# Moving the last weight pieces of batch 0 behind later keys, and reordering the late down products of batch 3

### Which function is being tuned?

```python
def qdq(x):                                    # int8 fake quantisation along the last axis
    s = max(max(abs(x), -1) / 127, 1e-8)
    return clip(round(x / s), -127, 127) * s
def xattn(x, cond):                            # 16 heads of 32
    q = qdq(x) @ qdq(wq).T + bq
    k, v = split(cond @ wkv.T + bkv, 2, axis=-1)
    o = softmax(q @ k.T / sqrt(32)) @ v        # per head
    return qdq(o) @ qdq(wp).T + bp
def ffn(x):                                    # 512 -> 1536 -> 512, weights rounded to fp8 e4m3
    fuse = silu(x @ e4m3(gate_w) * gate_scale) * (x @ e4m3(up_w) * up_scale)
    return fuse @ e4m3(down_w) * down_scale
x = x + tanh(g_xattn[0]) * xattn(layernorm(x), ctx_2048)
x = x + tanh(g_ffn[0]) * ffn(layernorm(x))
```

### Which lines change?

In batch 0 the magnitudes of the last four weight pieces were taken two ahead of the last value tile (V7) and two behind the low part of K0; now two are taken behind K3 and two behind K5. In batch 3 the twelve steps of LATE3 are split: seven (14 matmuls) stand behind the last projection PROJ3, and five behind LATE2; the last four steps of LATE2 move behind X2H01. VectorE takes up LATE2 after the low parts of the first half and the second half's normalisation, where it did so before them. Two banks of the order change with it. Nothing is added to the work or taken from it.

```diff
--- before.py
+++ after.py
@@ -133,10 +133,12 @@
 
 
 
+
 HALF = N // 2
-CHAIN_LATE = (CHAIN_LAST[0:5] + ["LATE1", "OQH0", "PROJ0", "PROJ1", "OQH1", "PROJ2", "PROJ3", "LATE2",
-                                 "X2H00", "X2H01", "LATE3"])
-LATE2_BEHIND = {"OQH0": range(0, 4), "OQH1": range(4, 8), "LATE2": range(8, FT)}
+CHAIN_LATE = (CHAIN_LAST[0:5] + ["LATE1", "OQH0", "PROJ0", "PROJ1", "OQH1", "PROJ2", "PROJ3",
+                                 "X2H00", "X2H01", "LATE2", "LATE3"])
+LATE_BEHIND = {"OQH0": (2, range(0, 4)), "OQH1": (2, range(4, 8)), "PROJ3": (3, range(0, 7)),
+               "LATE1": (1, range(FT)), "LATE2": (2, range(8, FT)), "LATE3": (3, range(7, FT))}
 X2_BEHIND = 2
 LAST_SEQ = (CHAIN_LATE + [f"GU{n}" for n in range(2 * X2_BEHIND)] + ["X2H10", "X2H11"]
             + [f"GU{n}" for n in range(2 * X2_BEHIND, 4 * FT)] + DOWN_SEQ)
@@ -146,7 +148,7 @@
 D_BANK = [{n: k % 8 if k < len(CHAIN) else FREE_RING[(k - len(CHAIN) + 2) % 4] for k, n in enumerate(seq)}
           for seq in D_SEQ[:B - 1]]
 
-_banks = (0, 1, 2, 3, 4, 5, 7, 0, 1, 2, 3, 4, 6, 5, 7, 0)
+_banks = (0, 1, 2, 3, 4, 5, 7, 0, 1, 2, 3, 4, 5, 7, 6, 0)
 D_BANK.append({n: _banks[k] if k < len(_banks) else (k + 1) % 8 for k, n in enumerate(D_SEQ[B - 1])})
 
 
@@ -1431,11 +1433,11 @@
                         ins.then_inc(x2_ready, 1)
                     first_residual(3)
                     half_moments(x_last, halves[1], x1_steps)
-                    down_tile(b - 1, 2, b, "LATE2")
                     x2_low(0)
                     dve.wait_ge(rstd_ready, variance_of_x2(b) + 1)
                     for ins in normalised(x2, x_last, halves[1]):
                         ins.then_inc(x2_ready, 1)
+                    down_tile(b - 1, 2, b, "LATE2")
                     down_tile(b - 1, 3, b, "LATE3")
                 else:
                     for t in range(NT):
@@ -1455,7 +1457,6 @@
                     dve.wait_ge(rstd_ready, variance_of_x2(b))
                     for ins in normalised(x2, xres):
                         ins.then_inc(x2_ready, 1)
-                    late_magnitudes(2)
                     next_v(7)
 
                 def beside(name):
@@ -1482,7 +1483,7 @@
                             key_difference(b + 1, 0)
                         beside(f"K{n}")
                         k_low(b + 1, n, d_bank(b, f"K{n}"), d_free)
-                        late_magnitudes(2 * (n == 0))
+                        late_magnitudes(2 * (n in (3, 5)))
 
                 for i in gates(b):
                     name = f"GU{2 * i + 1}"
@@ -1868,12 +1869,12 @@
                         continue
                     ahead = [lambda part=part: [maxima(b + 1, s) for s in part] for part in AHEAD[b].get(name, [])]
 
-                    if name != "LATE2":
+                    if name not in ("LATE2", "LATE3"):
                         bank_free(b, name)
                     if last and kind == "DOWN" and n == NT - 1:
                         released(b, f"DOWN{NT - 3}")
                     if kind == "LATE":
-                        for i in LATE2_BEHIND[name] if n == 2 else range(FT):
+                        for i in LATE_BEHIND[name][1]:
                             mm = down_step(b - 1, out, n, i)
                         mm.then_inc(d_full, 1)
                     elif kind == "OQH":
@@ -1882,7 +1883,7 @@
                                                        for t in range(2 * n, 2 * n + 2)], d_full)
                         if n == 0:
                             bank_free(b, "LATE2")
-                        for i in LATE2_BEHIND[name]:
+                        for i in LATE_BEHIND[name][1]:
                             down_step(b - 1, bank(d_bank(b, "LATE2")), 2, i)
                     elif kind == "X2H":
                         h, p = divmod(n, 10)
@@ -1910,6 +1911,10 @@
                         elif last:
                             pe.wait_ge(oqt_copied, b * CT + n // 2 + 1)
                         pair(out, [(oqT[:, k, n * P:(n + 1) * P], wpT[:, k, :]) for k in range(CT)], d_full)
+                        if last and n == NT - 1:
+                            bank_free(b, "LATE3")
+                            for i in LATE_BEHIND[name][1]:
+                                down_step(b - 1, bank(d_bank(b, "LATE3")), 3, i)
                     elif kind == "SX":
                         pe.wait_ge(diag_ready, (b + 2) * NT)
                         scales_product(out, d_full)
```

### Where does the old version spend its time?

One profiled execution on the slowest core, in us unless ns is written; L12 is line 12 of the kernel. 1 busy time (PEld: TensorE's weight loads), 2 busy tenths in 40 slices (PEclk: granted clock), 3 DMA queues, 4 the chain that ended last, 5 costly groups with the idle time before them and its releaser, 6 DMA issues.

```text
span 890.2 us, 14133 instructions
## 1 busy us (share of the span) xinstructions
PE 855.0 (96%) x5188; PEld 334.5 (38%) x5188; DVE 674.1 (76%) x1307; ACT 563.1 (63%) x771; POOL 256.3 (29%) x254
## 2 busy tenths in 40 slices
PE   7989999999899999899999999999999999999998
PEld 3432222354333322235433332225433322224984
DVE  5978967979766778878876768986967778779322
ACT  5758987752466569783555649885356779972440
POOL 1337767872257300020017700002002210011340
PEclk9999999999999999999999999999999999999999
DMA  9335334221111332200211143300010024200001
GB/s 322 124 92 151 89 112 112 83 83 44 47 46 39 101 108 60 48 1 1 48 30 48 38 120 91 76 5 1 15 39 1 1 52 113 57 1 25 14 1 48
DMA packets 37317, 55.32 MB, mean 62 GB/s; under 512 B 9024, under 2 KB 15488, under 8 KB 37248
## 3 DMA queue, kind: packets, MB, share of 16 engines
q1 hardware_dynamic: 35328, 48.13, 19.0%
q0 software_dynamic: 1920, 6.29, 2.4%
HBM read 31.21 MB, written 4.19 MB: 40 GB/s over the span
## 4 chain that ended last, share of the span: by engine, by line
PE 74%; DVE 11%; ACT 7%; issue 6%; DMA 0%; SPq 0%; ACTq 0%; DVEq 0%
PE ps L1552 37%; PE ps L1753 8%; PE ps L1716 8%; PE ps L1733 8%; ACT r L946 5%; PE ps L1688 4%; DVE acc L1236 4%; PE ps L1747 3%; PE ps L1536 2%; PE ps L1784 1%; PE ps L1761 1%; DVE kst L1211 1%; PE ps L1643 1%; DVE r L1211 0%; DVE q_reg L1178 0%
## 5 line engine op out<-in xcount | busy, mean ns | idle before, releaser
L946 ACT ACTIVATE r<-ps 128x1024 f32<-128x1024 f32 (+1 forms) x300 | 253.3, 902 | 54.2 <-PE ps L1716 51.7
L1211 DVE CUSTOM_DVE_ANT_0 kst<-ps,kst 128x512 f32<-128x512 f32 x192 | 124.5, 685 | 30.3 <-PE ps L1688 29.0
L1716 PE MATMUL ps<-qst,kst 97*128 97x512 f16 x512 | 137.1, 382 | 3.5 <-DVE acc L1316 1.8
L1733 PE MATMUL ps<-r,vv 128*32 128x512 f32 x1024 | 136.4, 604 | 3.4 <-ACT r L946 3.2
L1236 DVE TENSOR_TENSOR acc<-acc,r 128x1024 f32<-128x1024 f32 x120 | 138.7, 1216 | 0.0
L896 ACT ACTIVATE kst<-ps 128x1024 f32<-128x1024 f32 x96 | 98.1, 1022 | 54.2 <-PE ps L1621 53.9
L1552 PE MATMUL ps<-xs,w_up 128*128 128x512 f16 (+1 forms) x480 | 93.3, 337 | 0.0
L1552 PE MATMUL ps<-xs,w_gate 128*128 128x512 f16 (+1 forms) x480 | 93.2, 337 | 0.0
L1716 PEld LDWEIGHTS ps<-qst,kst 97*128 97x128 f16 x512 | 40.4, 97 | 139.3 <-ACT r L946 89.4
L1021 ACT ACTIVATE qst<-ps,gs_c 128x512 f32<-128x512 f32 (+1 forms) x60 | 36.1, 601 | 67.1 <-PE ps L1552 67.1
L1496 DVE SCALAR_TENSOR_TENSOR xq<-ps,us_c,qst 128x512 f32<-128x512 f32 (+1 forms) x60 | 38.6, 643 | 45.5 <-PE ps L1552 45.5
(11 more groups left out here) (204 smaller groups left out, 1399.0 us busy)
## 6 DMA issues: line engine op xcount, KB each, us to landing
kst<-k_reg SPq DMA_DIRECT2D x192, 64.0 KB
qst<-q_reg SPq DMA_DIRECT2D x192, 32.0 KB
xs<-in_x SPq DMA_DIRECT2D x4, 1024.0 KB, 6.9
cf<-in_ctxT POOLq DMA_DIRECT2D x16, 256.0 KB, 3.4
xres<-in_x SPq DMA_DIRECT2D x3, 1024.0 KB, 5.2
out<-xres SPq DMA_DIRECT2D x12, 256.0 KB, 2.0
acc<-in_down_w SPq DMA_DIRECT2D x10, 256.0 KB, 2.7
acc<-in_ctxT POOLq DMA_DIRECT2D x8, 256.0 KB, 3.3
```

The lines of the kernel that those rows point to most:

```text
L946: nc.scalar.activation(prob[:, s:s + heads, :], ps[:, first_bank:first_bank + heads, :], ACT.Exp, scale=SCALE).then_inc(exp_done, 1)
L1211: ins = nc.vector.tensor_tensor_reduce(kept(b, n)[:, k, :], bank(PAIR + k), kept(b, n)[:, k, :], 1.0, -3.0e38, ALU.add, ALU.max, mx[:, g % ...
L1716: mm = nc.tensor.matmul(bank(first_bank + k), kst[0:97, g % 2, j + k, t * P:(t + 1) * P], qst[0:97, g % 2, j + k, :], start=True, stop=True)
L1733: mm = nc.tensor.matmul(ps[j * DH:(j + 1) * DH, O_BANK, :], vv[:, t, h * DH:(h + 1) * DH], prob[:, p_slot(b, u, j), :], start=(t == 0), st ...
```

### How fast was the old version?

| | |
|---|---|
| timed, median of 3 | 893.6 us |
| profiled execution, its own time | 892.01 us |
| span of its profile | 890.2 us |
| TensorE (matmul) busy | 855.0 us, 96% |
| VectorE busy | 674.1 us, 76% |
| ScalarE busy | 563.1 us, 63% |
| GpSimd busy | 256.3 us, 29% |
| granted TensorE clock | 1.0 of full speed |
| chain that ended last, by engine | PE 74%, DVE 11%, ACT 7%, issue 6% |

### Faster or slower?

The edit hardly moved the run time (-0.34%).

The changed kernel takes 889.41 us (median of 5 runs, 889.03 to 889.50), the kernel before 893.58 us (median of 5, 890.72 to 894.18). The ratio is 0.9966, 95% interval 0.9954 to 0.9978, so between 2.0 and 4.1 us of 893.58 were won. The quotient of the two medians alone would be 0.9953, just under that interval, since these five runs of the kernel before took longer than most of its runs: 21 further runs of it, beside the first four experiments, have a median of 892.3 us, and 889.41 / 892.3 = 0.9967. The spans of the two profiles differ by 890.2 - 887.6 = 2.6 us.

What follows compares the result with a forecast made beforehand. TensorE, busy for 96% of the span, was taken as the bound, so only its waits could be won: 893.6 - 3.9 (batch 0) - 1.2 (batch 3) = 888.5 us, range 887.3 to 890.3.

Steps and rivals of the forecast that it cites:

- 3.9 us from batch 0: Batch 0: TensorE waits of 2.6, 1.2 and 0.4 us vanish, but for 0 to 0.5 us of the first.
- 1.2 us from batch 3: Batch 3: 14 LATE3 matmuls replace 8 of LATE2, shortening the 1.5 us wait for the normalised first half by about 1.2.
- the maxima of the next key come late by about 1 us: Batch 0, beside the keys: moved pairs delay the next key's maxima about 1 us, which the key's product should cover.
- The late load: Batch 0, pair behind K5: waits some 2 us, as buffers reload only after GpSimd has rounded the pair before.
- The rival to slower: Load wait behind K5 stalls VectorE; late maxima, banks and gates cost over 5.1 us; near 895 us; slower: chance 0.02.

Runs made afterwards that it cites:

- the first four experiments: Against the kernel before: batch 0 half alone, 890.54 us; batch 3 half alone, 890.72. Against the changed kernel: magnitudes singly, 885.83; second pair behind K6, 887.82.

### Why the direction was right and the size too large

The forecast was 888.5 us, 5.1 us less than 893.6: 3.9 us from batch 0 and 1.2 us from batch 3. Faster came true, but the move was smaller: 2.6 us between the two profiles, and a ratio of 0.9966 (0.9954 to 0.9978), where 5.1 us would be 0.9943. That the median of 889.41 us lies within 887.3 to 890.3 is luck of the starting point: the forecast counted from 893.6, the median of three runs that took longer than most of their kind. With the measured ratio 893.6 becomes 890.6 us, just outside the range, and counted from the 892.3 us of 21 further runs the forecast would have been 887.2 us.

**The main cause: two pairs of weight magnitudes moved beside key products were each longer than the room VectorE has there, and gave back 3.0 of the 3.9 us that were won by taking them from their old places.** The changed kernel has two new waits of TensorE for the maxima, 1.23 us after the pair behind K3 and 1.81 us after the pair behind K5. With the same four magnitudes taken one at a time behind K2, K4, K5 and K6 both waits are gone, the span is 884.0 us in place of 887.6 (0.4 of that won ahead of the keys), and the time is 885.83 us, ratio 0.9926 (0.9913 to 0.9940) to the kernel before.

**What would go, went.** Three waits in batch 0 were to vanish but for 0 to 0.5 us: 2.6 us at the first score difference became 0.3, the 1.2 us ahead of K0 and the 0.4 us ahead of K2 became nothing, 3.9 us together. With this half of the change alone the same waits went and the same new ones came: 4.4 us of waits became 3.5, and the ratio was 0.9980 (0.9971 to 0.9988). All three hung on VectorE's order, by the pair ahead of V7 and the pair behind K0.

**The step that failed: the maxima of the next key come late by about 1 us, "which the key's product should cover".** The maxima came 2.2 us later behind K3 and 3.1 us later behind K5, and the product covered neither: 1.23 and 1.81 us of waiting stood in the forecast at nothing. Three things were wrong in the step.

- A key product was taken as long enough to cover the delay. Score products follow each other every 3.02 us. But the scores are issued before the pair begins: those of 228.22 us wait while the pair runs from 229.03 to 231.19, their maxima end near 232.5, and TensorE wants the banks at 232.54 - 1.23 = 231.31. With the pair in place, the maxima were 1.23 us too late, so the room behind K3 was 2.16 - 1.23 = 0.93 us.
- Only the pair behind K5 was looked at, for its load. The pair behind K3, whose weights lay ready, costs 1.23 us by its length. VectorE also has the key difference of 0.69 us beside K3. With that pair moved to behind K1, where VectorE idles for 1.99 us, its wait is gone.
- The late load was foreseen at some 2 us of waiting, and was smaller: 0.85 us idle, 3.34 us for the pair in place of 2.16. But it fell on a spot with no room left. With the first pair moved to behind K1, so that the loads came in time, and the second still behind K5, TensorE's wait there is 0.63 us and not 1.81: a third of it was the pair's length, two thirds came with the load. The room behind K5 was 2.16 - 0.63 = 1.53 us, which is also 3.34 - 1.81; a single magnitude of 0.65 to 0.89 us fits both places.

**Batch 3: as forecast.** 14 matmuls at 0.22 us in place of 8 ahead of the first normalised half were to take 1.2 us out of its 1.5 us wait. It is 0.2 us now, and with this half of the change alone the span is 888.7 us against 890.2, ratio 0.9982 (0.9972 to 0.9991). Which of this half's two edits, the six more matmuls or VectorE's order, brought how much was not separated; six matmuls at 0.22 us make 1.3. VectorE's later work on the late tiles held nothing up: from the table load at the head of batch 3's list to the end it is 90.7 us, 1.2 us less than before.

**The rival to slower, a stall on the late load that spreads to banks and gates, was half true.** The stall came, but it ended with the next score product: the one after it, at 243.92 us, had no wait. The late loads also held the loads of batch 1's queries back, from 218.30 to 235.10 us, and those cost nothing: batch 1's units take 84.4 us from table load to table load (312.18 to 396.56 before, 310.78 to 395.16 after).

### What carries over to other kernels?

Idle time of a second engine is no room by itself: room is the time from when its input is ready to when the producer wants the bank back, less the work itself, and a filler must be shorter than that. Where two small fillers don't fit together, one at a time beside each product may fit, as here, where it took away both new waits, 3.0 us. When a buffer's refill hangs on the filler before it, count the whole round (VectorE, GpSimd, load) before two of them are put near each other.

### What did the runs show of the hardware?

The second instruction of a magnitude (VectorE, 128x512 bf16, input and output in SBUF) takes 0.29 us alone and took 1.12 us where it started beside an add of GpSimd on tiles in SBUF. GpSimd in the kernel after, the adds of the first late pair:

```profile
229.85 1.27 POOL L724 TENSOR_TENSOR acc<-acc 128x512 f32<-128x512 f32 x1 [20.18 <-DVE acc L1306]
231.20 1.16 POOL L726 TENSOR_TENSOR w_down<-acc 128x512 f16<-128x512 f32 x1
```

Its add runs from 229.85 to 231.12 us. VectorE's second bf16 magnitude starts at 230.14 and ends at 231.26, right behind it, where the first took from 229.48 to 229.77. It so appears to stand until GpSimd is done. With the magnitudes taken singly, all four of this instruction take 0.29 us. The page "SBUF — State Buffer" of the Trainium skill, section "Who interferes with whom", says that a VectorE instruction in a two-port mode and GpSimd lock a shared pair of ports from each other for a whole instruction; by that rule, the trace agrees, with a start 0.29 us into the add and an end 0.14 us after it. That the instruction ran in such a mode is an inference, since the trace names no mode. So 0.83 us of each pair's 2.16 were not its own work.

The same shows for another instruction that works from SBUF to SBUF, the key difference. In the kernel with single magnitudes:

```profile
227.07 1.16 POOL L726 TENSOR_TENSOR w_down<-acc 128x512 f16<-128x512 f32 x1
...
227.37 1.41 DVE L1185 CUSTOM_DVE_ANT_0 acc<-k_reg 128x512 f16<-128x512 f16 x1 [0.39 <-ACT k_reg L852]
```

It took 1.41 us in place of 0.69, and ended 0.55 us after GpSimd. The maxima, which read one input from PSUM and one from SBUF, kept their 0.68 us at 231.19 and 231.80 us in the kernel after, with GpSimd at work from 231.20 to 232.36.

The time of a run went with its mean granted clock by over a microsecond, with nothing changed in the kernel: 891.8 us at 1.0 (11 runs) and 893.2 us at 0.998 (8 runs). In the profile of the kernel after the granted clock was 0.78 of full speed between 70 and 75 us and 0.88 between 75 and 80, and 1.00 in the other stretches of 5 us between 50 and 100 us; between 74 and 76 us it was 0.50, the lower of its two levels (1.2 and 2.4 GHz). That is far from what the change touches. TensorE had been busy for 1.17 of the 2 us from 70 to 72 us; in the kernel before it was busy for 1.27 of the same 2 us, and its clock stayed at 1.00. Why it fell in the one and not in the other is open.
